# Counting edges by 97 blocks of 13 nodes with five chunks each, in place of 80 blocks of 16 nodes with six

### What is the reference?

```python
x = jax.random.normal(..., (1250, 768))
src, dst = randint(..., (40000,), 0, 1250), randint(..., (40000,), 0, 1250)
o = jnp.argsort(dst, stable=True); src, dst = src[o], dst[o]
...
def reference(x, src, dst, ...):
    h = relu(layernorm(x))
    x = x + gat(h)              # two attention layers, softmax over the edges of each destination
    h = relu(layernorm(x))
    x = x + gcn(h)              # two convolutions, relu between them
    return x
```

### What was edited?

Blocks hold 13 nodes instead of 16, so there are 97 of them (98 with a padding one that makes the number even), and each has five fixed chunks instead of six. A counting matmul has 130 moving columns instead of 160. The ring of one-hots holds ten blocks instead of seven. The 19 columns of `counts` past the last block are set to zero by GpSimd.

```diff
--- before.py
+++ after.py
@@ -32,14 +32,15 @@
 EJ = 4
 NS = NCH // EJ
 EP = NS
-WD = 16
-NW = NP // WD
+WD = 13
+HELD = (N + WD - 1) // WD
+NW = HELD + HELD % 2
 WK = WD * T
-FIX = 6
-SLOTS = 7
+FIX = 5
+SLOTS = 10
 OFFSET = 16384
 WG = 3
-GROUPS = [(wd, min(WG, NW - wd)) for wd in range(0, NW, WG)]
+GROUPS = [(wd, min(WG, HELD - wd)) for wd in range(0, HELD, WG)]
 
 CW = 256
 CHUNKS = [(c, min(CW, N - c)) for c in range(0, N, CW)]
@@ -570,6 +571,7 @@
     h_ready, h_out = sem("h_ready"), sem("h_out")
     spilled = [sem("spilled0"), sem("spilled1")]
     rows_done, row_out, al_done, al_ready = sem("rows_done"), sem("row_out"), sem("al_done"), sem("al_ready")
+    pad_counts = sem("pad_counts")
     diag, mask_ready, d_step, deg_f_ready, deg_done = sem("diag"), sem("mask_ready"), sem("d_step"), sem("deg_f_ready"), sem("deg_done")
     top_step, top_ready, top_t, reduced = sem("top_step"), sem("top_ready"), sem("top_t"), sem("reduced")
     s_step, shift_ready, shift_t, shift_out = sem("s_step"), sem("shift_ready"), sem("shift_t"), sem("shift_out")
@@ -605,7 +607,7 @@
 
     def windows_after(n):
 
-        return range(n * NW // (FIRST - 3), (n + 1) * NW // (FIRST - 3)) if n < FIRST - 3 else range(0)
+        return range(n * HELD // (FIRST - 3), (n + 1) * HELD // (FIRST - 3)) if n < FIRST - 3 else range(0)
 
     def groups_after(n):
 
@@ -668,6 +670,7 @@
 
         @block.gpsimd
         def _(pool_):
+            nc.gpsimd.memset(counts[:, :, HELD * WD:NP], 0).then_inc(pad_counts, 1)
             pool_.wait_ge(rows_done, 1)
             pool_.wait_ge(wlo_done, HEADS * KD)
             nc.gpsimd.memset(hs[:, :, 0, HID:HID + 2].bitcast(fp32), 1.0).then_inc(ones_done, 1)
@@ -880,6 +883,7 @@
                 columns(n)
                 if n == FIRST - 2:
                     dve.wait_ge(win_out, len(GROUPS))
+                    dve.wait_ge(pad_counts, 1)
                     extra_chunks()
                 if n == FIRST - 1:
                     dve.wait_ge(vhi, 1)
```

### Where does the old version spend its time?

One profiled execution on the slowest core, in us unless ns is written; L12 is line 12 of the kernel. 1 busy time (PEld: TensorE's weight loads), 2 busy tenths in 40 slices (PEclk: granted clock), 3 DMA queues, 4 the chain that ended last, 5 costly groups with the idle time before them and its releaser, 6 DMA issues. The chain is left out here.

```text
span 1234.1 us, 17461 instructions
## 1 busy us (share of the span) xinstructions
PE 1135.5 (92%) x7119; PEld 1063.4 (86%) x7119; DVE 848.9 (69%) x1374; ACT 507.9 (41%) x1037; POOL 24.5 (2%) x39
## 2 busy tenths in 40 slices
PE   1699999997999999999999999957999899999998
PEld 1588887777999999899989999847999899889998
DVE  7897886939876888588866788578775832351263
ACT  1313233126655655466545666125445723341111
POOL 5000000002000000000000000000000000000000
PEclk9899999999999999999999999877999999999999
DMA  5023313002002010111002000004100400000311
GB/s 203 9 57 107 120 51 112 9 1 82 31 1 82 5 52 1 35 52 52 1 1 86 27 27 1 1 14 125 43 35 27 150 1 1 16 23 1 123 67 62
DMA packets 27618, 58.44 MB, mean 47 GB/s; under 512 B 3492, under 2 KB 6152, under 8 KB 27536
## 3 DMA queue, kind: packets, MB, share of 16 engines
q1 hardware_dynamic: 27344, 56.96, 14.1%
q10 hardware_dynamic: 192, 0.32, 0.1%
HBM read 41.73 MB, written 15.54 MB: 46 GB/s over the span
## 5 line engine op out<-in xcount | busy, mean ns | idle before, releaser
L1253 PE MATMUL banks<-hs,ring_hi 128*128 128x258 f32 (+1 forms) x1600 | 301.7, 290 | 4.0 <-DVE ring_lo L508 2.1
L1253 PEld LDWEIGHTS banks<-hs,ring_hi 128*128 128x128 f32 (+1 forms) x1600 | 250.1, 190 | 5.7 <-issue 2.5
L1253 PE MATMUL banks<-hs,ring_lo 128*128 128x258 f32 (+1 forms) x800 | 228.1, 285 | 0.0
L482 ACT ACTIVATE e<-banks,al 128x256 f32<-128x256 f32 (+1 forms) x500 | 194.0, 492 | 22.3 <-PE banks L467 22.3
L1253 PEld LDWEIGHTS banks<-hs,ring_lo 128*128 128x128 f32 (+1 forms) x800 | 151.9, 190 | 0.0
L490 ACT ACTIVATE ring_hi<-pf 128x512 fp32r<-128x512 f32 (+1 forms) x125 | 81.7, 654 | 161.5 <-DVE pf L501 158.4
L1281 PE MATMUL banks<-w_hi,oT_hi 128*128 128x384 f32 (+1 forms) x320 | 111.6, 349 | 11.3 <-DVE rows L1000 5.5
L499 DVE TENSOR_TENSOR e<-e 128x512 f32<-128x512 f32 (+1 forms) x125 | 84.6, 677 | 39.1 <-ACT e L482 38.9
L1281 PE MATMUL banks<-w_hi,oT_lo 128*128 128x384 f32 (+1 forms) x320 | 110.9, 347 | 0.0
L1281 PE MATMUL banks<-w_lo,oT_hi 128*128 128x384 f32 (+1 forms) x320 | 110.8, 346 | 0.0
L1137 PE MATMUL banks<-w_hi,xT_hi 128*128 128x512 f32 x240 | 98.6, 411 | 3.5 <-DVE w_lo L802 3.5
(11 more groups left out here) (267 smaller groups left out, 2117.3 us busy)
## 6 DMA issues: line engine op xcount, KB each, us to landing
h_scratch<-stage SPq DMA_DIRECT2D x30, 256.0 KB, 2.0
hs<-h_scratch SPq DMA_DIRECT2D x30, 256.0 KB, 2.8
w_st<-in_L_gnn_W SPq DMA_DIRECT2D x4, 1536.0 KB, 10.6
w_st<-in_L_gnn_W SPq DMA_DIRECT2D x16, 384.0 KB, 3.4
gw_st<-in_L_gnn_W SPq DMA_DIRECT2D x12, 384.0 KB, 3.9
xr<-in_x SPq DMA_DIRECT2D x9, 384.0 KB, 6.9
rows<-in_x SPq DMA_DIRECT2D x9, 384.0 KB, 3.3
x_scratch<-rows SPq DMA_DIRECT2D x9, 384.0 KB
```

Of the source, the lines that this page charges most:

```text
L482: last = nc.scalar.activation(self.e[:, local % 2, a, i, 0:n], self.p_shift[:, a, 0:n], ACT.Exp, bias=scores[a][:, g * G + i:g * G + i + 1])
L1253: last = nc.tensor.matmul(p_a[0:m, dt, half, 0:HH], wt.ring[a][:, s // G, s % G, dt * P:dt * P + m], hs[:, s, b, half * HH:(half + 1) * HH ...
```

### What were the times without the change?

| | before |
|---|---|
| device time, median of three | 1232.4 us (1225.87 to 1234.49) |
| profiled execution | 1236.01 us, span 1234.1 us |
| TensorE matmul busy | 1135.5 us (92%) |
| VectorE busy | 848.9 us (69%) |
| ScalarE busy | 507.9 us (41%) |
| mean granted TensorE clock | 0.971 |

### What did the forecast say?

The prediction took TensorE's counting matmuls to bound the changed stage and VectorE's chain to set the front. It summed 1232.4 - 5.3 (matmuls) + 1.4 (front) = 1228.5 us, with a range of 1221 to 1236 us.

### Did it help?

Change in run time: -0.35%.

| | before | after |
|---|---|---|
| device time, median | 1231.51 us (22 runs) | 1227.93 us (22 runs) |
| ratio of after to before | | 0.9965, 95% interval 0.9951 to 0.9978 |
| first product of nodes and weights starts | 53.53 us | 54.88 us |
| 27 stretches of counting matmuls, sum | 32.39 us | 27.74 us |
| first score row starts | 215.74 us | 212.20 us |

The kernel is 3.6 us faster; the interval of the ratio allows 2.7 to 6.0 us. A stretch is counted from the start of its first counting matmul to the start of the next product on TensorE; the first score row is the first work of TensorE after the 30 tiles.

A forecast was written before the change was run, and what follows sets the result against it.

The forecast's parts named there:

- TensorE bounds the stage, so VectorE's savings do not count: Counting stage: TensorE's matmuls show no idle time before them; VectorE idles 9.8 us waiting for them, so its savings gain nothing.
- VectorE would only wait longer: Counting stage: what VectorE saves on the one-hots should only lengthen its wait for TensorE, 9.8 us before the change.
- The one-hots would cost 76 us in place of 92 us: VectorE in the counting stage: 97 one-hots of 1,300 elements for 80 of 1,920, scaled by elements some 76 for 92 us.
- The matmuls would give back 5.3 us: TensorE's counting matmuls: 480 at 68 ns become 485 at 55 ns, 5.9 us less, counted as 5.3 us for changeover per visit.
- The strongest rival: the weight load of 128 columns sets the pace, and the time ends near 1234 us: Counting matmuls: 68 ns is the load-matmul pair's pace; matmuls cost 0.3 us more, front 1.4 us, about 1234 us; no chance stated.
- The front would cost 1.4 us: VectorE's chain before the first product: up to 1.1 us for 392-element search groups, about 0.3 us for wider neighbours.
- The later stages do not change: Stages after the one the change touches: claimed unchanged, with no term in the sum.

### Why was the prediction right, and which steps of it were off?

**The main cause.** The kernel is 3.6 us faster because its counting matmuls stream 130 columns instead of 160, and TensorE sets the time of that stage. In the trace the 27 stretches in which they hold TensorE shrank from 32.39 to 27.74 us in total. With the moving columns alone cut to 130, and blocks, one-hots and front as before, the stretches shrank to 27.59 us and the kernel took 1225.81 us beside 1229.06 us for the kernel before. From the changed kernel's gain of 4.65 us, and 0.24 us more in the rest of the stage, the front (VectorE's work ahead of the first product of nodes and weights) took 1.35 us back: 4.65 + 0.24 - 1.35 = 3.54 us, which is where the first score row stands (215.74 to 212.20 us), and the medians differ by 3.58 us, closer than their interval of 2.7 to 6.0 us could promise. The prediction had the gain at 3.9 us. That its absolute time, 1228.5 us, lies 0.6 us from the measured 1227.93 us is partly luck, as it started from the median of three runs that spread over 8.6 us.

- *TensorE bounds the stage, so VectorE's savings do not count.* Right. TensorE had no idle time before its counting matmuls in either kernel. VectorE was busy 11.7 us less between 55 and 210 us, and that bought nothing by itself: with its one-hots left at 1,149 ns the gain from 130 columns came almost whole. The exception was 0.9 us in four stretches, where the old one-hots came just too late for the faster TensorE (27.59 us in place of 26 times 1.00 and once 0.67 us, 26.7 us). So the lighter one-hots do not make the gain, but they keep it from shrinking. ScalarE's six more evictions held nothing up either, as TensorE had no idle time before its counting matmuls.
- *VectorE would only wait longer.* Right: from 55 to 210 us it was idle for 37.8 us in place of 26.1 us. It waited elsewhere, though: ahead of the one-hots 8.4 us in place of 9.8 us, and 19.3 us for the next weights, as the ring of ten lets VectorE run ahead to them. With seven slots in use it waited 21.5 us ahead of the one-hots and 10.1 us for the weights, and the kernel was as fast (0.9972 of the kernel before, with ten slots 0.9965).
- *The one-hots would cost 76 us in place of 92 us.* Off by a little, with no weight in the sum. Scaling by elements missed the fixed part of an operation: 1,920 elements took 1,151 ns and 1,300 took 827 ns, which is 0.52 ns an element and about 150 ns fixed, so the durations of 97 add up to 80 us. One-hots that follow each other overlap by some 80 ns in the records (they start 1,069 and 746 ns apart), so about 70 ns of the fixed part is left in their pace.
- *The matmuls would give back 5.3 us.* The mechanism was right, the term was somewhat too large: 4.65 us in the stretches. With blocks and one-hots as before, the matmuls started 36, 56.7 and 69.2 ns apart at 80, 130 and 160 columns, and at 56.7 ns the changed kernel's stretches would have given back about 5.4 us. But its own 130-column matmuls started 58.3 ns apart, which cost about 0.7 us. What differs is where the rows of the one-hots lie: 260 bytes apart in the changed kernel, 320 bytes before. In the changed kernel's trace 97 matmuls have a moving row that starts at a multiple of 16 bytes in the ring, and the next matmul starts 55 to 58 ns after them. Another 97 have one that starts 8 bytes past such a multiple, and there it is 58 to 61 ns. The rest are of both kinds. With seven slots, where other blocks get these places, it is the same (55 to 57 and 59 to 61 ns). So the loss goes with the place of the rows; that the place causes it was not tested. The Trainium skill, TensorE: Matmul & The Clock Gate, section Wait — 56ns, not 53.3ns?, puts start to start of back-to-back matmuls in a warm array (the upper clock level) at N / 2.4 GHz plus about 2.5 ns, which by an estimate is 35.8, 56.7 and 69.2 ns. The traces agree within 0.5 ns with the rows as before, and the changed kernel is 1.6 ns over.
- *The strongest rival: the weight load of 128 columns sets the pace, and the time ends near 1234 us.* It fell. With 80 moving columns and the same loads a stretch of 18 matmuls took 0.65 us, 36 ns for a load and its matmul. At 160 columns load and matmul start at the same pace in the profile, and nothing there tells which one leads; only a run with other columns does.
- *The front would cost 1.4 us.* Right in the sum, 1.35 us, but by luck, as two errors cancel. The search on 392 instead of 320 elements was put at up to 1.1 us; searching 98 blocks alone moved the first product by 0.70 us, as part of each operation does not grow with the elements. The neighbours were put at 0.3 us and took 0.65 us. Of that 0.6 us are the writes to `parts_of`, which took 1,043 and 610 ns instead of 844 and 512 ns for 490 instead of 480 elements. They stayed at 845 and 514 ns in the run that only searched more blocks, so this belongs to the layout of 98 blocks of five; what in that layout costs was not tried.
- *The later stages do not change.* The medians bear it out within that interval. The two profiled executions alone would not: they differ by 8.5 us, and 5.0 us of that lie between the first score row and the second layer's sums, a part that the change does not touch. Most of it is the granted clock, as told below.

### What carries over to other kernels?

When small matmuls stand on the critical path, cut the columns they stream, even if a few more of them are needed: 485 matmuls of 130 columns cost 4.65 us less here than 480 of 160, and down to 80 columns the loads stayed hidden. Look at where the rows of the new layout start as well: rows 260 bytes apart went with 58.3 ns a matmul where rows 320 bytes apart had 56.7 ns, and whether padding them gives the 0.7 us back is the next thing to try. Price work that is divided more finely with its fixed part (a one-hot started 0.52 ns an element plus about 70 ns after the last), and look at the bookkeeping that scales with the number of blocks: it took back 1.35 of 4.9 us. Before cutting further, see how close the engine behind is: VectorE had idled for 9.8 us ahead of its one-hots, and yet with 80 columns they kept TensorE waiting for some 4 us.

### What did the runs show of the hardware that was not expected?

The same pause of TensorE was followed by a stretch at the lower of its two clock levels in one execution and not in another. Busy time of the engines and granted clock of the kernel before (column PEclk, after the five engines), in two stretches of the attention layer:

```profile
400.00:500.00 100.00, 95.90 (x691) 94.08 (x690) 82.07 (x123) 56.57 (x128) 0.00 (x0) 0.98 0.07 22
500.00:600.00 100.00, 93.88 (x665) 91.46 (x664) 81.21 (x131) 58.01 (x131) 0.00 (x0) 0.98 0.14 43
```

and of the changed kernel:

```profile
400.00:500.00 100.00, 96.13 (x708) 94.01 (x708) 83.86 (x130) 57.58 (x131) 0.00 (x0) 1.00 0.05 17
500.00:600.00 100.00, 95.99 (x700) 94.36 (x701) 80.22 (x123) 57.47 (x128) 0.00 (x0) 1.00 0.14 43
```

TensorE did the same kind of work, busy 94 to 96% of the time, at 0.98 in one and 1.00 in the other. The 0.98 comes from one low stretch in each row. At the same point of three heads in turn TensorE waits 1.84 us for VectorE. Its busy time and granted clock around the first of these waits, in the kernel before and then at the same point of the changed kernel:

```profile
402.00:405.00 3.00, 1.16 (x7) 1.00 0.03 7
405.00:409.00 4.00, 4.00 (x16) 0.57 0.00 0
```

```profile
398.00:401.00 3.00, 1.16 (x7) 1.00 0.01 3
401.00:405.00 4.00, 4.00 (x25) 1.00 0.00 0
```

In the kernel before the clock fell to 0.50 (1.2 GHz) behind the wait, and TensorE started 16 matmuls in the 4 us in which it started 25 in the changed kernel. The same happened at the next head, at 538 us. From the first of these waits to the second took 133.3 us in the kernel before and 131.2 us in the changed one, and from the second to the third 132.6 and 130.8 us. That is 3.9 us of the 5.0 us that the changed kernel's profiled execution gained past the stage that the change touches. At the third wait the clock fell in both kernels. The medians of 22 runs do not show this gain, so a difference of a few microseconds in this kernel has to be read from the stage, or from many runs, and not from two spans.
